# Graph attention on one core: other banks, rings and lags in the edge loop

## What was changed

The queries get three banks (two before), the sums a ring of five single banks (two pairs before), and the gathered rows a ring of eight slots (five before). The space comes from the scores: four quads of them are kept and a running maximum is carried along. The lags in steps change from 1 to 3 for query plus key and tanh, from 2 to 4 for scores and weights, from 3 to 5 for the sums, from 4 to 6 for their addition; the source one-hots are made two steps later, and VectorE adds sums before it forms scores.

```diff
-        score = sb(lists, "scores", [PARTS, NTS], f32)
-        RING, LOB = 5, 3
+        SCORES = 4
+        score = sb(lists, "scores", [PARTS, SCORES, QUAD], f32)
+        most = sb(lists, "highest_scores", [PARTS, QUAD], f32)
+        RING, LOB = 8, 3
...
-        QK, SM = [bank[0], bank[1]], [bank[4], bank[5], bank[6], bank[7]]
+        QK, SM = bank[0:3], bank[3:8]
+        QKS, SMS = len(QK), len(SM)
+        KEYS, SCORED, SUMMED, ADDED, ONEHOTS = 3, 4, 5, 6, 2
...
-        TAIL = 5
+        TAIL = ADDED + 1
...
-                    if q >= 2:
-                        e.wait_ge(added_qk, q - 1)
+                    if q >= QKS:
+                        e.wait_ge(added_qk, q - QKS + 1)
...
-                q = step - 3
+                q = step - SUMMED
                 if 0 <= q < limit:
                     r = q % RING
                     e.wait_ge(weighted, q + 1)
-                    if q >= 2:
-                        e.wait_ge(accumulated, (q - 1) * QUAD)
                     for j in range(QUAD):
                         o = j % 2 * SUMS
-                        made = e.matmul(SM[q % 2 * 2 + j // 2][:, o:o + SUMS], ohw[:, q % 3, j, :], slot[:, r, j, A:SLOT], start=True, stop=True)
+                        pair = (q * QUAD + j) // 2
+                        if j % 2 == 0 and pair >= SMS:
+                            e.wait_ge(accumulated, 2 * (pair - SMS + 1))
+                        made = e.matmul(SM[pair % SMS][:, o:o + SUMS], ohw[:, q % 3, j, :], slot[:, r, j, A:SLOT], start=True, stop=True)
...
-                q = step - 1
+                q = step - KEYS
...
+                q = step - ADDED
+                if 0 <= q < limit:
...
+                    e.wait_ge(totalled, q + 1)
...
-                q = step - 2
+                q = step - SCORED
...
-                    e.tensor_reduce(score[:, q * QUAD:(q + 1) * QUAD], ephi[:, k], AX.X, ALU.add).then_inc(scored, 1)
-                q = step - 4
+                    if q >= SCORES:
+                        e.wait_ge(weights_made, q - SCORES + 1)
+                        e.wait_ge(highest_kept, q - SCORES + 1)
+                    e.tensor_reduce(score[:, q % SCORES, :], ephi[:, k], AX.X, ALU.add).then_inc(scored, 1)
+                q = step - SCORED - 1
                 if 0 <= q < limit:
...
+                    e.tensor_tensor(most[:, :], most[:, :], score[:, q % SCORES, :], ALU.max).then_inc(highest_kept, 1)
```

More of the change, by code:

```diff
@@ L812, in gnn_program @@
         lo = sb(lists, "src_in_block", [PARTS, NTS], bf16)
-        score = sb(lists, "scores", [PARTS, NTS], f32)
-        RING, LOB = 5, 3
+        SCORES = 4
+        score = sb(lists, "scores", [PARTS, SCORES, QUAD], f32)
+        most = sb(lists, "highest_scores", [PARTS, QUAD], f32)
+        RING, LOB = 8, 3
+        assert 4 * -(-NTS // PARTS) * PARTS <= NB * SUMS
         slot = sb(lists, "gathered", [PARTS, RING, QUAD, SLOT], f32)
@@ L826, in gnn_program @@
         lows_b = sums[:, 2 * -(-NTS // PARTS) * PARTS:3 * -(-NTS // PARTS) * PARTS].bitcast(bf16)
-        vi = score[:, :].bitcast(i32)
+        vi = sums[:, 3 * -(-NTS // PARTS) * PARTS:3 * -(-NTS // PARTS) * PARTS + NTS].bitcast(i32)
         NR = -(-NTS // PARTS)
@@ L878, in vector_lists @@
             line.did(e.tensor_copy(lo[:, :], vi))
+            line.after()
             line.did(e.tensor_scalar(part0[:, :], part[:, :], 0.0, None, ALU.add))
@@ L917, in gnn_program @@
         times_phi, scored, weights_made, weighted = sem("times_phi"), sem("scored"), sem("weights_made"), sem("weighted")
-        totalled, accumulated = sem("totalled"), sem("accumulated")
+        totalled, accumulated, highest_kept = sem("totalled"), sem("accumulated"), sem("highest_score_kept")
         row_max, core_max, shift_made, eps_made = sem("row_max"), sem("core_max"), sem("shift_made"), sem("eps_made")
@@ L923, in gnn_program @@
         pass_sems = [*gathered, *lows_loaded, sums_cleared_vector, sums_cleared_pool, onehots_made, onehots_T_made, queried, added_qk, tanh_made,
-                     times_phi, scored, weights_made, weighted, totalled, accumulated, row_max, core_max, shift_made, eps_made, *steps_over.values()]
-        QK, SM = [bank[0], bank[1]], [bank[4], bank[5], bank[6], bank[7]]
+                     times_phi, scored, weights_made, weighted, totalled, accumulated, highest_kept, row_max, core_max, shift_made, eps_made, *steps_over.values()]
+        QK, SM = bank[0:3], bank[3:8]
+        QKS, SMS = len(QK), len(SM)
+        KEYS, SCORED, SUMMED, ADDED, ONEHOTS = 3, 4, 5, 6, 2
         H3 = NB * SUMS // 3
@@ L998, in tensor_steps @@
                         for s_ in range(3):
-                            made = e.matmul(QK[q % 2][:, j * A:(j + 1) * A], ohT[:, c % 2, o:o + PARTS], q3[:, bass.ds(b + s_ * A, A)],
+                            made = e.matmul(QK[q % QKS][:, j * A:(j + 1) * A], ohT[:, c % 2, o:o + PARTS], q3[:, bass.ds(b + s_ * A, A)],
                                             start=s_ == 0, stop=s_ == 2)
                     made.then_inc(queried, 1)
-                q = step - 3
+                q = step - SUMMED
                 if 0 <= q < limit:
@@ L1023, in scalar_steps @@
                     e.wait_ge(scored, q + 1)
-                    e.activation(wexp[:, q % 3, :], score[:, q * QUAD:(q + 1) * QUAD], ACT.Exp, bias=NSHIFT).then_inc(weights_made, 1)
+                    e.activation(wexp[:, q % 3, :], score[:, q % SCORES, :], ACT.Exp, bias=NSHIFT).then_inc(weights_made, 1)
                     e.wait_ge(weights_made, q + 1)
@@ L1036, in vector_steps @@
                 e.memset(sums[:, 2 * H3:NB * SUMS], 0.0).then_inc(sums_cleared_vector, 1)
-                if SURE < NC:
-                    e.memset(score[:, SURE * CHUNK:NTS], -1e30)
+                e.memset(most[:, :], -1e30).then_inc(sums_cleared_vector, 1)
             for step in range(first, end):
@@ L1046, in vector_steps @@
                     e.tensor_scalar(ohT[:, c % 2, :], lob[:, c % LOB, :], part0[:, :], None, ALU.is_equal).then_inc(onehots_T_made, 1)
+                q = step - ONEHOTS
+                if 0 <= q < limit and q % QUADS_PER_CHUNK == 0:
+                    c = q // QUADS_PER_CHUNK
                     if c >= 2:
@@ L1057, in vector_steps @@
                     e.wait_ge(gathered[r], 16 * QUAD * (q // RING + 1))
-                    e.tensor_tensor(slot[:, r, :, ROW:ROW + A], QK[q % 2][:, 0:QUAD * A].rearrange("p (j f) -> p j f", f=A), slot[:, r, :, 0:A],
+                    e.tensor_tensor(slot[:, r, :, ROW:ROW + A], QK[q % QKS][:, 0:QUAD * A].rearrange("p (j f) -> p j f", f=A), slot[:, r, :, 0:A],
                                     ALU.add).then_inc(added_qk, 1)
-                q = step - 2
+                q = step - ADDED
+                if 0 <= q < limit:
+                    if q % QUADS_PER_CHUNK == 0:
+                        load_blocks(e, regs, 1, q * QUAD)
+                    e.wait_ge(totalled, q + 1)
+                    if q == 0:
+                        e.wait_ge(sums_cleared_vector, 3)
+                        e.wait_ge(sums_cleared_pool, 1)
+                    for j in range(QUAD):
+                        t = q * QUAD + j
+                        o = j % 2 * SUMS
+                        b = e.snap(regs[t % CHUNK], min_val=0, max_val=(NB - 1) * SUMS)
+                        if t:
+                            e.wait_ge(accumulated, t)
+                        e.tensor_tensor(sums[:, bass.ds(b, SUMS)], sums[:, bass.ds(b, SUMS)], SM[t // 2 % SMS][:, o:o + SUMS],
+                                        ALU.add).then_inc(accumulated, 1)
+                q = step - SCORED
                 if 0 <= q < limit:
@@ L1067, in vector_steps @@
                     e.wait_ge(times_phi, q + 1)
-                    e.tensor_reduce(score[:, q * QUAD:(q + 1) * QUAD], ephi[:, k], AX.X, ALU.add).then_inc(scored, 1)
-                q = step - 4
-                if 0 <= q < limit:
[L1071 to L1084, removed]
+                    if q >= SCORES:
[3 more added lines that the diff above has]
+                q = step - SCORED - 1
+                if 0 <= q < limit:
+                    e.wait_ge(scored, q + 1)
+                    if q:
+                        e.wait_ge(highest_kept, q)
+                    else:
+                        e.wait_ge(sums_cleared_vector, 3)
+                    e.tensor_tensor(most[:, :], most[:, :], score[:, q % SCORES, :], ALU.max).then_inc(highest_kept, 1)
         def over(e, name):
@@ L1328, in _ @@
                 over(e, "vector")
-                e.tensor_reduce(RMAX, score[:, :], AX.X, ALU.max).then_inc(row_max, 1)
+                e.tensor_reduce(RMAX, most[:, :], AX.X, ALU.max).then_inc(row_max, 1)
                 e.wait_ge(shift_made, 1)
```

## The program it belongs to

```python
q = (X @ Wq)[src]                       # 64 wide
k = (X @ Wk)[dst]
e = jnp.tanh(q + k)
scores = e @ Wphi
scores = scores - jnp.max(scores)       # over all edges
exp_scores = jnp.exp(scores)
denom = segment_sum(exp_scores, src)
alpha = exp_scores / (denom[src] + 1e-09)
msg = alpha[:, None] * ((X @ Wy_w + Wy_b)[dst] + e @ We)
out = segment_sum(msg, src)
x = layernorm(x + out)
```

## Baseline

| | |
|---|---|
| median of three runs | 6487.3 us (6485.56 to 6488.55) |
| the profiled execution | 6485.52 us, span 6483.7 us |
| busy, TensorE matmul / weight load | 4405.9 / 3400.3 us (68% / 52%) |
| busy, VectorE / ScalarE / GpSimd | 3771.6 / 2688.2 / 3510.5 us (58% / 41% / 54%) |
| mean granted TensorE clock | 0.674 |

### One profiled run, no edit

One profiled execution on the slowest core, in us unless ns is written; L12 is line 12 of the kernel. 1 busy time (PEld: TensorE's weight loads), 2 busy tenths in 40 slices (PEclk: granted clock), 3 DMA queues, 4 the chain that ended last, 5 costly groups with the idle time before them and its releaser, 6 DMA issues. The chain is left out here.

```text
span 6483.7 us, 97106 instructions
## 1 busy us (share of the span) xinstructions
PE 4405.9 (68%) x26353; PEld 3400.3 (52%) x26353; DVE 3771.6 (58%) x8689; ACT 2688.2 (41%) x8743; POOL 3510.5 (54%) x3561
## 2 busy tenths in 40 slices
PE   4989999985666666666656666666666666566667
PEld 4844444444555555555555555555555555555556
DVE  4499999985455454554454544444554544554546
ACT  2467777763333333333333333333333333333336
POOL 1012222226666666666666666666666666666662
PEclk9966666656666676666666666666666666676667
DMA  2200000003333333333333333333333333333334
GB/s 73 56 8 4 4 4 4 4 14 94 89 90 89 89 90 87 89 90 89 90 88 88 90 90 90 90 87 89 90 90 89 90 87 90 89 90 88 89 86 102
DMA packets 279581, 478.42 MB, mean 74 GB/s; under 512 B 91964, under 2 KB 198878, under 8 KB 278814
## 3 DMA queue, kind: packets, MB, share of 16 engines
q0 software_dynamic: 166144, 326.27, 18.9%
q1 hardware_dynamic: 82612, 134.56, 6.4%
q10 hardware_dynamic: 30314, 11.31, 0.7%
HBM read 456.42 MB, written 20.60 MB: 74 GB/s over the span
## 5 line engine op out<-in xcount | busy, mean ns | idle before, releaser
L975 POOL DMA_INDIRECT gathered<-table,dst_rows x3296 | 3189.2, 968 | 1704.8 <-issue 883.2
L1010 PE MATMUL bank<-gathered,weighted_onehots 128*128 128x193 f32 x6592 | 2142.5, 493 | 708.5 <-DVE block_sums L1083 606.4
L1010 PEld LDWEIGHTS bank<-gathered,weighted_onehots 128*128 128x128 f32 x6592 | 1784.8, 297 | 773.0 <-issue 721.8
L1083 DVE TENSOR_TENSOR block_sums<-block_sums,bank 128x193 f32 x3296 | 1170.0, 355 | 1325.4 <-remote 853.6
L999 PE MATMUL bank<-q_parts,src_onehots_T 128*128 x9888 | 1054.8, 224 | 1157.0 <-issue 977.0
L999 PEld LDWEIGHTS bank<-q_parts,src_onehots_T 128*128 128x128 bf16 x9888 | 823.3, 112 | 1564.7 <-issue 1438.4
L1019 ACT ACTIVATE gathered<-gathered 128x256 f32<-128x256 f32 x824 | 346.3, 420 | 2921.5 <-DVE gathered L1058 1757.9
L1030 ACT ACTIVATE weighted_onehots<-src_onehots,edge_weight 128x128 f32<-128x128 bf16 x3296 | 1073.5, 396 | 26.9
L1058 DVE TENSOR_TENSOR gathered<-bank,gathered 128x256 f32<-128x256 f32 x824 | 347.0, 421 | 1111.8 <-remote 886.7
L760 ACT ACTIVATE col_records<-col_onehots,record_low 128x64 f16<-128x64 bf16 x3223 | 803.4, 424 | 262.6 <-DVE col_onehots L708 262.6
L801 POOL DMA_INDIRECT sorted_list<-sorted_groups,unit_destinations x248 | 294.9, 1189 | 898.0 <-DVE sorted_groups L737 835.9
(11 more groups left out here) (175 smaller groups left out, 2032.1 us busy)
## 6 DMA issues: line engine op xcount, KB each, us to landing
src_in_block_rows<-src_in_block_list SPq DMA_DIRECT2D x206, 512.0 KB
gathered<-table,dst_rows POOLq DMA_INDIRECT x3296
table<-in_x ACTq DMA_DIRECT2D x4, 1562.5 KB
x_in<-in_x SPq DMA_DIRECT2D x24, 256.0 KB, 2.9
x_again<-in_x SPq DMA_DIRECT2D x48, 128.0 KB, 2.3
out<-out_rows SPq DMA_DIRECT2D x48, 128.0 KB, 1.9
sorted_list<-sorted_groups,unit_destinations POOLq DMA_INDIRECT x248
table<-k_and_q ACTq DMA_DIRECT2D x24, 128.0 KB, 2.0
```

What stands on the lines that cost most here:

```text
L975: e.indirect_dma_start(slot[:, r, j, 0:ROW], None, table, bass.IndirectOffsetOnAxis(ap=gidx[:, t:t + 1].bitcast(u32), axis=0)).then_inc(ga ...
L1010: made = e.matmul(SM[q % 2 * 2 + j // 2][:, o:o + SUMS], ohw[:, q % 3, j, :], slot[:, r, j, A:SLOT], start=True, stop=True)
L1083: e.tensor_tensor(sums[:, bass.ds(b, SUMS)], sums[:, bass.ds(b, SUMS)], SM[q % 2 * 2 + j // 2][:, o:o + SUMS], ALU.add).then_inc(accumulat ...
```

## Forecast, written ahead of the run

GpSimd's gathers and TensorE's work were taken as two near limits on the main part's 824 quads, rubbing a little: about 5.17 us a quad instead of 5.94, 637 us saved, 5850 us; 8 times in 10 between 5730 and 6080 us.

## Measured

The edit hardly moved the run time (+0.37%).

The changed kernel takes 6507.88 us (median of nine runs, 6506.02 to 6527.01) against 6487.77 us before: a ratio of 1.0037, 95% interval 1.0027 to 1.0048. It is 0.37% slower where 10% faster was forecast. The spans of the two profiled executions, 6505.1 and 6483.7 us, differ by 21.4 us.

What follows compares the result with a forecast made beforehand.

Steps and rivals of the forecast that it cites:

- GpSimd's 822 us of waiting: Main part: GpSimd works 4072 of 4894 us and waits 822 us for free slots, the most that running without waits saves.
- TensorE's issue gaps, 977 us: Before the query matmuls in the main part: some 977 us of TensorE's issue gaps, kept in its time after the change.
- the waits for VectorE (786 us): TensorE's waits for VectorE in the main part, 606.4 + 180 = 786 us at most, which the change could remove.
- The two limits, 4072 us for GpSimd and 4276 us for TensorE: Main part without the waits: GpSimd's work 4072 us; TensorE's 3197 + 977 + 102 = 4276 us, saving 618 us.
- The slower side: Main part: TensorE's issue gaps pace it and grow as waits vanish; some 25 us added, 6512 us; chance of slower 0.03.
- The price of the longer lags: End of the main part: two further steps to drain, some 10 us by the 5 us of a quad.

## Looking back

### Why the prediction was wrong

The main cause: the gathers themselves hold TensorE. When GpSimd has issued them back to back for a while, many of TensorE's register and semaphore instructions take 0.7 us in place of 0.05 (1005 of 11533 in the changed kernel), and the semaphores of sums that finish then come some 3.9 us late, when the gathers pause. With the gathers left out after the first eight quads, everything else of TensorE unchanged, each of these semaphores came 0.01 us behind its matmul and the kernel fell from 6507.9 to 5122.7 us. So the main part runs in bunches: TensorE frees two slots, GpSimd makes eight gathers, stops for want of a slot, and about 1.9 us later TensorE's results for the next two quads appear. Eight times 0.978 + 0.30 us, and 1.89 - 0.30 us more at the pause, are 11.8 us for two quads; the trace shows 11.90 us after and, in bunches of eight gathers, 11.88 us before. The change touched neither the number of gathers nor the hold, so the pace of the main part stayed, and the longer lags made the end later.

Point by point:

- *GpSimd's 822 us of waiting were counted as what a deeper ring removes.* This is the step that failed. More slots do not shorten this wait: it lasts until TensorE's held semaphores come through. In one millisecond GpSimd stood 167.7 us for slots before, 162.0 us with eight slots, and 160.1 us with the change but five slots, which took 6495.8 us.
- *TensorE's issue gaps, 977 us, were taken as its own fixed cost, beside which the waits for VectorE (786 us) could go.* They are largely an effect of the gathers: with the gathers left out, at most 46 of the 858.5 us of idle time before the query matmuls was anything but a wait for VectorE. The register instructions between the matmuls are not the reason for them: without these the kernel still took 6461.9 us, with 1219.5 us of issue gaps. And the wait of the sums for VectorE did go (708.5 to 291.0 us idle), but VectorE then stood longer for the late semaphores (1325.4 to 2351.6 us before its additions) and TensorE for VectorE's next step (890.4 us before the queries).
- *The two limits, 4072 us for GpSimd and 4276 us for TensorE, were treated as independent, with the larger as the bound.* The forecast did not even keep to that bound: 4276 us leaves 618 us to save, and it took 637. The limits are not independent: one engine's work slows the other. With only three of the four gathers of a quad made, a quad should have cost the 4.27 us that it takes without any, as three gathers need only 3.77 us; it took 9.1 us for two quads, six gathers and a pause, and the kernel 5360.8 us. With two of the four made, where GpSimd has long gaps, the kernel took 5133.7 us, as good as without gathers.
- *The slower side was named rightly in its time, by luck, and not in its reason.* The forecast said that the kernel would be slower, 6512 us, if TensorE's issue gaps paced it and grew as the waits went. It came to 6507.9 us, but the gaps come from the gathers and not from TensorE's stream. Given 3%, it deserved far more: the pause of 2 us, after eight gathers in 359 of 385 bunches and after twelve in 23, and the name "remote" before it were in the trace of before and called for an explanation.
- *The price of the longer lags was sized about rightly, at some 10 us.* From the start of the last gather to the end of the last addition it is 19.11 us before and 30.12 after, 11.01 us more. The stretch from the first gather to the last grew by 10.24 us (4892.93 to 4903.17), the first gather starts 2.12 us later, and the part behind the last addition is 1.97 us shorter: 11.01 + 10.24 + 2.12 - 1.97 = 21.40 us, the whole difference of the spans. What made the 10.24 us in the loop is not shown.

Shown: that gathers issued back to back delay TensorE's progress and semaphores, that the rhythm follows their number (11.90 us for two quads with eight gathers, 9.1 with six), and that neither the bytes (6498.5 us with a third of them), nor the ring (6495.8 us with five slots), nor the register instructions (6461.9 us without them) explain it. Not shown: which part of the core the two share, and why a bunch is nearly always two quads. Every execution timed here was recorded at least in its span and clock, so it is not excluded either that the recording has a part in the hold.

The Trainium skill's page "DMA: Bandwidth & Descriptors", section "SWDGE vs HWDGE vs iDMA", says that GpSimd computes in software a pair of descriptors for each transfer of a DMA that it issues. The trace agrees in so far as a gather of 128 rows takes 976 ns with 64 numbers a row and 978 ns with 192.

### What to carry to other kernels

Two engines with spare time on the page need not be able to use it: before adding buffers, ask why the wait ends when it does, and be suspicious of a rhythm that stays the same to a tenth of a microsecond while the work in it varies. If a semaphore is raised long after the matmul that raises it, or the profile calls the sender "remote", leave out the suspected neighbour for one run; here leaving out the gathers took one short edit and showed 1385 us. In this kernel, where gathers of 128 rows run nearly without a break beside TensorE, fewer of them were the lever, and thinner rows, a deeper ring and more banks were not.

### What the runs showed of the hardware

- Gathers issued back to back by GpSimd slow TensorE. Register and semaphore instructions of about 50 ns took around 700 ns in 1005 of 11533 cases in the changed kernel, and over 500 ns in 11 with the gathers left out; finished sums were reported 3.72 us late in the median, against 0.01 us. The hold sets in during a bunch: sums that ended in its second microsecond were reported at once, those that ended 6 to 9 us after its start some 3.9 us late. VectorE and ScalarE show nothing like it: an addition of sums took 355 ns with gathers and without, a scaling of one-hots 398 and 396 ns, and every update on record from VectorE's additions of query and key and from ScalarE's scalings came within 0.3 us of the instruction's end.
- The effect goes with the number of gathers, not with the bytes: half of the gathers cost 11 us in the whole kernel, less than runs of one kernel differ, three quarters 238 us (5360.75 - 5122.72), all of them 1385 us; with a third of the bytes the time changed by under 10 us.
- The Trainium skill's page "TensorE: Matmul & The Clock Gate", section "The cost: per-tile semaphore tail", gives a formula for how long the semaphore increments of matmuls packed as tiles trail behind them; by it one tile with one increment trails by 56 ns, an estimate. The run without gathers agrees in that its updates come 0.01 us behind the modelled end; with gathers the measurement differs, and decides: 3.72 us.
- The granted TensorE clock was 0.652 of full speed in the changed kernel and 0.773 without gathers, so a part of the 1385 us may be the clock's. The rhythm does not follow the clock: two quads took 11.81 to 11.99 us in 389 of 394 cases, though the granted clock changed between its two levels of 1.2 and 2.4 GHz throughout, and 11.81 us without the register instructions, where the mean granted clock was 0.713.
